# Biases and residual inside the FFN products by a scaled diagonal, group 1's operand in halves, shorter inverse roots, and row copies on ScalarE

## The chip, the cores and the metric

One Trainium2 chip with 8 cores. Every core runs the same program on its own four of the 32 sequences; nothing is exchanged. A core has TensorE (PE, with its weight loads PEld), VectorE (DVE), ScalarE (ACT), GpSimd (POOL) and SyncE (SP), which here only issues transfers. The metric is the device time in us of the slowest core. All times below are us unless marked otherwise.

## What is computed

x and the context are 32 x 64 x 512. Cut to what matters:

```
q = layernorm(x, axis=-1) @ Wq;   k = ctx @ Wk;   v = ctx @ Wv          # per column of 512, 8 heads of 64
q = softmax over the 64 of a head * 64**-0.5;   k = softmax over the 512 columns
out = Wo @ (k v^T applied to q) + bo
x = x + out / max(norm(out), 1e-12) * g * 8
h = layernorm(x) * gamma + beta
h = fake_quant(h) @ fake_quant(w1).T + b1;   h = gelu(h)
h = fake_quant(h) @ fake_quant(w3).T + b3
return x + h
# fake_quant(a): s = max(max|a| over the row / 127, 1e-8);  round(a / s) * s
```

## The kernel before, in words

A core has four sequences b = 0..3 of 64 channels by 512 columns. Until the attention's end it works a sequence at a time, then in two groups g of two sequences, each a tile of 128 rows by 512: group 0 is sequences 0 and 1, group 1 sequences 2 and 3.

Per sequence PE makes eight **guard** products (L1065, 512 columns), whose row maxima DVE takes (`maximum`, L698 and L700) as the shift of the exponentials; `k_row` and `q_rows` turn the maxima into operand rows. Then come eight **logits** blocks (L1103/L1104 for k, L1106/L1107 for q), each two accumulating products: one on the stack `cS`/`qS` (the value in fp32r on the upper 64 rows, what the rounding left on the lower 64, so 128 rows in all) and one on `cA`/`qA`, which holds the rounded 64 rows once more and the shift rows. ScalarE takes the exponentials (L478). `kv` (L1118) multiplies exponentials and values in plain fp32, `m_rows` (L1130) applies the output projection with its bias row `bo`, `m_normalise` (L716) writes `Mblk`, and `attend` (L1148) makes four blocks of 128 columns, which DVE divides (L732) and POOL, for the last blocks DVE, adds over the heads. Squares, a sum and an inverse root (`rsqrt`: a shifted-integer seed, a cubic step and a Newton step) give the norm, `normalise` applies it, and `residual_transpose` (L1178) brings a group's rows into bank X.

The feed-forward part of a group is a chain: residual sum (`x1`, L809), statistics, inverse root, `z` (L818, L821), largest value (L830), scale and inverse, rounding (`first_round` on ScalarE for group 0, L837 on DVE for group 1), four transposes on PE (L1195), the copy to bf16 on ScalarE (L509, two per operand), four or eight products (L1213), scaling by row and column (L853), the bias b1 (POOL L352 for group 0, DVE L842 for group 1), gelu, and the same again with w3, to which the residual plus b3 is added at the end (POOL L357, DVE L840). The weights are quantised along the way: largest values (L757), scale and inverse on DVE, `weight_rows` on POOL, `weight_transposes` on PE, copies to bf16 on ScalarE. `keep_warm` (L1225) issues products of zeros.

Each engine runs a written list in order: `POOL_STEPS` for POOL, and the calls at the end of each engine's function for the others. SyncE's list is in order too. In it stand eight copies within the chip's memory (`aux_rows`, L227), each of which waits until ScalarE has written `cS` or `qS`; whatever stands behind one waits with it. The buffer `x_rows` holds the four x blocks and later w3, so w3 is issued only after POOL's `q_lo3`.

Of the kernel before, what the change touches and what calls it, by code (L numbers as in the profile page):

```python
# [37 lines left out]
CUBIC = 0.375 ** 0.5  # L38

WARM_MATMULS = 9  # L40
# [12 lines left out]
    "warm", "magic", "neg_magic", "identb", "wk_lo0", "q_sel", "g8", "ident16",  # L53
# [4 lines left out]
    ("weight", 0), ("k_row", 3), ("q_rows", 3), ("residual", 0), ("weight", 1), ("weight", 2), ("weight", 3),  # L58
    ("residual", 1), ("scales", 1), ("ffn_in", 0), ("ffn_out", 0), ("ffn_in", 1), ("ffn_out", 1),
]  # L60
P_OF = {"p0": (0, 1), "p1": (1, 2), "p2": (2, 4)}
RSQRT = ["w", "seed", "sq0", "cubic", "poly", "y0", "wy", "half", "y1"]
# [3 lines left out]
         ["x1", "bn", "aggr", "x1g", "z", "amax1", "s1", "inv1", "round1", "u_0", "u_1", "ub_0", "ub_1", "top_0", "top_1", "amax2",  # L66
          "s2", "inv2", "round2", "f_0", "f_1", "out_0", "out_1"]]

FFN_FROM = {"u_1": "round1", "ub_0": "u_0", "ub_1": "u_1", "top_0": "ub_0", "top_1": "ub_1", "f_1": "round2", "out_0": "f_0",
            "out_1": "f_1"}  # L70
# [5 lines left out]
def build(nc, x2, c2, ctxT, xg, wq2, wk2, wv, woT, bo, g2, rowsB, w1, w3, out):  # L76
# [14 lines left out]
    with ExitStack() as es:  # L91
# [27 lines left out]
        x_rows, cin = sb("x_rows", [P, NB, N]), [sb(f"cin{b}", [P, N]) for b in range(NB)]  # L119
        xin = [x_rows[:, b, :] for b in range(NB)]  # L120

        fw_raw = [sb("fw_raw", [P, FO, N]), x_rows]
# [72 lines left out]
        def rs_at(k, name):  # L195

            return RSQRT.index(name) + (0 if k[0] == "n" else 1)

# [72 lines left out]
        def _(pool):  # L271
# [113 lines left out]
            wq_lo()  # L385
            wk_lo1()
            q_lo(1)
            c_lo(2)
            q_n(2)
            q_lo(2)  # L390
            q_n(3)
# [1035 lines left out]
```

## Time and profile before

| | us |
|---|---|
| median of 3 runs (105.2 to 106.58) | 106.53 |
| the profiled execution | 105.95 |
| its span, core 1, the slowest | 104.2 |
| spans of the eight cores | 98.5 to 104.2 |
| PE / DVE / POOL / ACT busy on core 1 | 91.8 / 79.5 / 50.7 / 47.9 |

The span runs from a core's first to its last instruction; what lies around it makes 1.75 in this execution. PE's busy time includes the warming products, and products overlap, so a busy PE is not a PE at its peak. The window rows further down give busy time per engine with the number of instructions in brackets; a row of a timeline gives start, length, engine, line, operation, output and input, and in square brackets the idle time ahead of it and what ended that.

### The profile page before, as it was taken

Reading aid. Unit: us, or ns where it says so; the run is one execution under the profiler, and the core shown is the slowest. Engines: PE = TensorE matmul, PEld = TensorE weight load, DVE = VectorE, ACT = ScalarE, POOL = GpSimd, SP = SyncE. Lnnn points to the kernel's source line nnn. Section 1 sums busy time; section 2 is a strip of 40 time slices with the busy share of each in tenths; the row PEclk is TensorE's granted clock in tenths of the full one; section 3 lists DMA queues with packets and bytes.
Section 4 is the critical chain, followed back from the end, with each engine's and each line's share of the span. In section 5 each row is a group of like instructions: output and inputs, shape, how many; then the busy total and the mean of one; then the engine's idle time right before and its main releaser. Section 6 shows DMA issues by size and latency. Waiting matters only on the chain.

```text
span 104.2 us, 1663 instructions; the slowest of 8 cores (98.5 to 104.2 us)
## 1 busy us (share of the span) xinstructions
PE 91.8 (88%) x543; PEld 56.8 (55%) x543; DVE 79.5 (76%) x238; ACT 47.9 (46%) x81; POOL 50.7 (49%) x71
## 2 busy tenths in 40 slices
PE   5939999989999999995799999998996795995990
PEld 1213374547675876861567777587863352443450
DVE  1527795999899969945969749669999998976860
ACT  4222039844835697413227845444144907055410
POOL 7895000689300289998376592264891000193040
PEclk9999999999999999999999999999999999999999
DMA  2899950767100020799800000000000000000005
GB/s 73 181 197 289 345 176 0 195 135 305 79 0 0 0 50 0 220 307 259 314 16 0 3 0 6 0 0 0 0 3 0 0 6 0 0 0 0 0 13 189
DMA packets 3818, 8.76 MB, mean 84 GB/s; under 512 B 610, under 2 KB 1122, under 8 KB 3426
## 3 DMA queue, kind: packets, MB, share of 16 engines
q1 hardware_dynamic: 3810, 8.66, 28.9%
q8 instruction: 4, 0.07, 0.3%
q14 instruction: 4, 0.03, 0.1%
HBM read 7.09 MB, written 0.52 MB: 73 GB/s over the span
## 4 chain that ended last, share of the span: by engine, by line
PE 44%; DVE 23%; DMA 15%; issue 5%; POOL 4%; ACT 4%; SPq 1%; DVEq 1%; POOLq 0%
DMA x_rows<-w 7%; PE U L1148 7%; PE G L1118 7%; PE A L1065 6%; PE G L1225 5%; DMA wk_raw<-wk 4%; DMA Aext<-bo 4%; PE U L1225 3%; PE B L1106 3%; DVE V L732 3%; PE B L1103 2%; POOL qS L315 2%; PE B L1104 2%; PE B L1107 2%; PE G L1130 2%
## 5 line engine op out<-in xcount | busy, mean ns | idle before, releaser
L1148 PEld LDWEIGHTS U<-Mblk,Eq 128*128 128x128 f32 x112 | 14.3, 190 | 5.9 <-DVE V L732 3.1
L1148 PE MATMUL U<-Mblk,Eq 128*128 128x130 f32 x112 | 15.1, 277 | 2.2 <-DVE V L732 1.8
L1225 PE MATMUL U<-warm 128*128 128x512 bf16 x63 | 15.9, 380 | 0.1
L1118 PE MATMUL G<-Ek,cT 128*65 128x512 f32 x32 | 15.9, 594 | 0.0
L478 ACT ACTIVATE Ek<-B 128x512 f32<-128x512 f32 x16 | 9.4, 594 | 8.0 <-PE B L1104 7.7
L698 DVE TENSOR_REDUCE nmk<-A 128x1 bf16<-128x512 f32 x16 | 10.7, 681 | 1.9 <-PE A L1065 1.7
L322 POOL TENSOR_TENSOR t<-V 128x512 f32<-128x512 f32 x6 | 7.6, 1272 | 9.1 <-DVE V L732 8.9
L478 ACT ACTIVATE Eq<-B 128x512 f32<-128x512 f32 x16 | 9.3, 598 | 5.7 <-PE B L1107 5.3
L1225 PE MATMUL G<-warm 128*128 128x512 bf16 x24 | 10.4, 577 | 1.3 <-DVE magic L858 1.3
L700 DVE TENSOR_REDUCE nmq<-A 128x8 bf16<-128x512 f32 x16 | 10.5, 680 | 0.6 <-PE A L1065 0.4
L1065 PE MATMUL A<-cS,wkS 128*128 128x512 f32 x16 | 8.8, 572 | 1.7 <-ACT wkS L437 1.7
L732 DVE TENSOR_TENSOR V<-U,rs 128x512 f32<-128x512 f32 x14 | 9.6, 687 | 0.3
L1225 PEld LDWEIGHTS U<-warm 128*128 128x128 bf16 x63 | 5.9, 98 | 6.3 <-issue 1.0
L300 POOL TENSOR_TENSOR cS<-cin,cS 64x512 fp32r<-64x512 f32 x3 | 3.8, 1276 | 9.6 <-DVE nmr L690 9.4
L1103 PE MATMUL B<-wkS,cS 128*128 128x512 f32 x16 | 8.3, 520 | 0.0
L1106 PE MATMUL B<-qS,wqS 128*128 128x512 f32 x16 | 7.6, 476 | 0.0
L1065 PE MATMUL A<-wqS,qS 128*128 128x512 f32 x16 | 7.3, 485 | 0.0
L725 DVE RECIPROCAL rs<-U 128x8 f32<-128x8 f32 x14 | 2.8, 203 | 5.7 <-PE U L1148 5.6
L352 POOL TENSOR_TENSOR cin<-cin,ffn_rows 128x512 f32<-128x512 f32 x1 | 1.3, 1268 | 12.2 <-DVE cin L853 12.2
L309 POOL TENSOR_SCALAR qn<-x_rows,ry_p,nmr 64x512 f32<-64x512 f32 x3 | 2.3, 776 | 9.1 <-DVE nmr L690 8.8
L1225 PEld LDWEIGHTS G<-warm 128*128 128x128 bf16 x24 | 2.9, 138 | 6.9 <-issue 5.6
L1107 PE MATMUL B<-qA,wqA 72*128 72x512 f32 x16 | 6.3, 397 | 0.0
(157 smaller groups left out, 185.1 us busy)
## 6 DMA issues: line engine op xcount, KB each, us to landing
cin<-c SPq DMA_DIRECT2D x4, 256.0 KB, 5.3
x_rows<-x SPq DMA_DIRECT2D x4, 256.0 KB, 7.5
fw_raw<-w SPq DMA_DIRECT2D x1, 1024.0 KB, 6.1
x_rows<-w SPq DMA_DIRECT2D x1, 1024.0 KB, 7.8
ffn_rows<-rowsB SPq DMA_DIRECT2D x1, 1024.0 KB, 9.6
cT<-ctxT SPq DMA_DIRECT2D x1, 520.0 KB, 7.9
cA<-cS SPq DMA_DIRECT2D x4, 128.0 KB, 5.5
qA<-qS SPq DMA_DIRECT2D x4, 128.0 KB, 2.5
```

The source lines that it names most:

```text
L322: ins = pool.tensor_tensor(t1[:, :, :, :], V[hf][:, :, 0:4, :], V[hf][:, :, 4:8, :], ALU.add)
L478: act.activation(dst, B[n % 2][:, :], ACT.Exp).then_inc(exp_a, 1)
L698: ins = dve.tensor_reduce(nmk[:, b, n, GUARD:KK], guard_bank(i), AX, ALU.max, negate=True)
L700: ins = dve.tensor_reduce(nmq[:, b, n - 4, GUARD:KQ], guard_bank(i).rearrange("p (h d) -> p h d", h=H), AX, ALU.max, negate=True)
L732: dve.tensor_tensor(V[j // 2][:, j % 2, :, :].rearrange("p (q h) c -> p q h c", q=NP), u_buffer(b, j)[:, :].rearrange("p (q s) -> p q s", ...
L1065: pe.matmul(guard_bank(i), lhsT, rhs, start=True, stop=True).then_inc(guard_t, 1)
L1103: pe.matmul(bank, cS[b][:, cols], wkS[:, :], start=True, stop=False)
L1106: pe.matmul(bank, wqS[:, cols], qS[b][:, :], start=True, stop=False)
L1107: last = pe.matmul(bank, wqA[:, cols], qA[b][:, :], start=False, stop=True)
L1118: last = pe.matmul(G[0:KK, :], cT[:, b, j, :], Ek[b % 2][:, j, :], start=j == 0, stop=j == NJ - 1)
L1148: last = pe.matmul(bank[:, q * UW:q * UW + MW], Eq[b][:, q, j * P:(j + 1) * P], Mblk[b % 2][:, q, :], start=True, stop=True)
L1225: pe.matmul(bank[:, 0:512], warm[:, 0:P], warm[:, :], start=True, stop=True)
```

## The change

1. **Row copies.** The eight transfers `aux_rows` are gone. ScalarE writes `cA` and `qA` itself (`c_again`, `q_again`), by the same operation as for the stack, on 64 rows.
2. **Buffers and queue.** w3 goes to the context's buffer (now one tile `c_rows`), and waits for the context's copies; `u` and `f` lie in `x_rows`. The row `g` moves from the second place of SyncE's list to the 16th, `xr1` forward.
3. **Inverse roots.** A polynomial of fourth degree in y*y*w, in Horner form, replaces the cubic and the Newton step: 7 operations for one column (9 before), 8 for `p2` (9), 7 for the blocks `n` (8).
4. **Biases and residual.** A diagonal matrix of a group's row inverses (`diagonal`, ScalarE) times the bias row divided by the column scales (`b1s`, POOL), or times the residual likewise (`xs`, POOL), opens the accumulation in PSUM (`ffn_bias`, fp32). The scaling after the products restores both. The adds `ub`, `out` on DVE and `ub0`, `out0` on POOL are gone. The column inverses come by four transposes and a copy for each weight (`weight_inverses`, `inverses_copy`).
5. **Group 1's operand** is rounded and transposed in halves; ScalarE copies the first half to bf16, DVE the second (`tr`).
6. **Order.** The lists of all engines are new, with other counts of warming products (11 instead of 9 at the start), and the table for gelu is loaded before the weight copies, not between them.

The core of the diff:

```diff
-            sp.dma_start(g8[:, :], g2).then_inc(g_in, 16)
...
-            aux_rows(0, c_hi, cS, cA, cA_in)
...
+            sp.dma_start(g8[:, :], g2).then_inc(g_in, 16)
             sp.dma_start(fw_raw[0][:, :, :], w1).then_inc(w_in[0], 16)
-            aux_rows(3, q_hi, qS, qA, qA_in)
-            sp.wait_ge(pool_done, pool_at(f"q_lo{NB - 1}"))
+            sp.wait_ge(c_lo0_v, 1)
+            sp.wait_ge(pool_done, max(pool_at(f"c_lo{b}") for b in range(1, NB)))
+            for b in range(NB):
+                sp.wait_ge(c_hi[b], 1)
+                sp.wait_ge(c_again_a[b], 1)
             sp.dma_start(fw_raw[1][:, :, :], w3).then_inc(w_in[1], 16)
...
+            def first_bias_scaled():
+                step("b1s")
+                pool.wait_ge(ffn_in, 16)
+                pool.wait_ge(rsw_a[0], 1)
+                pool.tensor_tensor(b1s, rsw[0], b1B[:, :], ALU.mult).then_inc(pool_done, 1)
...
+            def residual_scaled(g):
+                step(f"xs{g}")
+                pool.wait_ge(rsw_a[1], 1)
+                pool.tensor_tensor(x1b[g][:, :], x1b[g][:, :], rsw[1], ALU.mult).then_inc(pool_done, 1)
...
+            def c_again(b):
+                act.wait_ge(c_in[b], 16)
+                act.activation(cA[b][0:C, :], cin[b][0:C, :], ACT.Copy).then_inc(c_again_a[b], 1)
...
+            def diagonal(g, i):
+
+                act.wait_ge(ffn_v[g], ffn_at(g, f"inv{i + 1}"))
+                act.wait_ge(kv_t, 3)
+                act.activation(diag[2 * g + i], ident[:, :], ACT.Identity, scale=inv[:, g, i:i + 1]).then_inc(diag_a[g], 1)
...
+                    elif name == "h3":
+                        ins = dve.scalar_tensor_tensor(t, e, c3, e, ALU.add, ALU.mult)
+                    elif name == "h2":
+                        ins = dve.scalar_tensor_tensor(t, t, c2, e, ALU.add, ALU.mult)
+                    elif name == "h1":
+                        ins = dve.scalar_tensor_tensor(t, t, c1, e, ALU.add, ALU.mult)
...
+                    elif name.startswith("tr"):
+                        i = half
+                        dve.wait_ge(hT_t[g], 2 * i + 2)
+                        ins = dve.tensor_scalar(hT[g][:, i, 2:4, :].rearrange("p j r -> p (j r)"), T_BANK[2].bitcast(F16), -ROUND16,
+                                                None, ALU.add)
...
+                pe.wait_ge(diag_a[g], i + 1)
+                width = N // (1 + g)
+                for half in range(1 + g):
+                    pe.matmul((B[1], A)[g][:, half * 512:half * 512 + width], diag[2 * g + i],
+                              (b1s, x1b[g][:, :])[i][:, half * width:(half + 1) * width], start=True, stop=False)
```

The order of SyncE's transfers before, from the x block of sequence 3 to w3 (`cA<-cS` and `qA<-qS` are the copies that wait for ScalarE):

```order
L246 DMA x_rows<-x2 128x512
L247 DMA cin2<-c2 128x512
L227 DMA qA0<-qS0 64x512
L249 DMA cin3<-c2 128x512
L227 DMA cA1<-cS1 64x512
L251 DMA Aext<-bo 1x64
L227 DMA qA1<-qS1 64x512
L227 DMA cA2<-cS2 64x512
L254 DMA fw_raw<-w1 128x2048
L227 DMA qA3<-qS3 64x512
L257 DMA x_rows<-w3 128x2048
```

and now:

```order
L245 DMA x_rows<-x2 128x512
L246 DMA xr1<-xg 128x512
L247 DMA c_rows<-c2 128x512
L248 DMA c_rows<-c2 128x512
L249 DMA Aext<-bo 1x64
L250 DMA g8<-g2 128x1
L251 DMA fw_raw<-w1 128x2048
L257 DMA c_rows<-w3 128x2048
```

The copies are gone, so `bo` and w1 stand directly behind the input blocks, and the first wait in the list is the one ahead of w3.

On PE, in group 1's second half of the feed-forward part, before (G is the bank of the transposes, A that of the products, `cin1` the gelu's output):

```order
L1213 MATMUL X<-wT1,hT0 128x512 x4
L1195 MATMUL G<-ident16,cin1 128x128 x4
L1225 MATMUL U<-warm 128x512 x5
L1213 MATMUL A<-wT1,hT1 128x256 x8
L1225 MATMUL U<-warm 128x512 x5
```

and now (the diagonals lie in `Ek0`, the scaled residual in `xr1`):

```order
L1277 MATMUL B1<-wT1,hT0 128x512 x4
L1243 MATMUL G<-ident16,x_rows 128x128 x2
L1243 MATMUL U<-ident16,x_rows 128x128 x2
L1261 MATMUL A<-xr1,Ek0 128x256 x2
L1289 MATMUL U<-warm 128x512
L1277 MATMUL A<-wT1,hT1 128x256 x8
```

The transposes are in two pairs, and the diagonal product and one warming product take the place of five warming products.

On DVE, around group 1's first rounding, before (`z1` is rounded in place; `cin0` is group 0's u):

```order
L853 SCALAR_TENSOR_TENSOR cin0<-X,sc,swB0 128x512
L832 TENSOR_SCALAR sc<-am 128x1
L834 RECIPROCAL inv<-sc 128x1
L837 TENSOR_SCALAR z1<-z1,inv 128x512
L830 TENSOR_REDUCE am<-cin0 128x1
```

and now:

```order
L893 SCALAR_TENSOR_TENSOR x_rows<-B1,sc,swB0 128x512
L882 TENSOR_SCALAR z1<-z1,inv 128x256 x2
L869 TENSOR_REDUCE am<-x_rows 128x1
L873 TENSOR_SCALAR hT1<-U 128x256
```

The scale and its inverse moved ahead of group 0's scaling, the rounding became two operations, and the copy of the operand's second half stands behind group 0's largest value.

## Rows read from the trace of the kernel before

**Rows 1.** The cores: us from first to last instruction, mean granted TensorE clock.
```profile
core 0: 98.5 us, clock 1.000
core 1: 104.2 us, clock 1.000
```

**Rows 2.** Windows, core 1: length, busy us of PE, PEld, DVE, ACT, POOL; PEclk; DMA.
```profile
6.96:15.07 8.11, 8.11 (x38) 4.04 (x39) 6.40 (x25) 1.50 (x3) 2.28 (x6) 1.00 0.92 287
15.07:72.38 57.31, 54.92 (x335) 37.22 (x333) 45.75 (x126) 32.02 (x56) 32.33 (x39) 1.00 0.29 86
72.38:104.20 31.82, 24.76 (x164) 14.36 (x164) 25.67 (x85) 11.82 (x20) 10.52 (x13) 1.00 0.05 17
```

**Rows 3.** The same columns for core 0, from its first logits product on.
```profile
11.77:66.73 54.96, 54.64 (x334) 37.40 (x333) 46.94 (x135) 32.15 (x56) 32.34 (x39) 1.00 0.34 106
66.73:98.50 31.77, 24.76 (x164) 14.37 (x164) 25.67 (x85) 11.79 (x20) 10.53 (x13) 1.00 0.05 17
```

**Rows 4.** Timeline of PE on core 1: start, length, line, operation, tiles, count.
```profile
1.27 4.02 PE L1225 MATMUL G<-warm 128*128 128x512 bf16 x9 [1.27 <-DVE magic L858]
...
6.96 1.19 PE L1065 MATMUL A<-cS,wkS 128*128 128x512 f32 x2 [1.68 <-ACT wkS L437]
...
11.42 2.21 PE L1225 MATMUL G<-warm 128*128 128x512 bf16 x6
```

**Rows 5.** Timeline of PE on core 0, the same columns.
```profile
6.13 0.71 PE L1065 MATMUL A<-cS,wkS 128*128 128x512 f32 x2 [1.01 <-ACT wkS L437]
...
8.49 1.47 PE L1225 MATMUL G<-warm 128*128 128x512 bf16 x6
```

**Rows 6.** Timeline of SyncE's DMA issues on core 1.
```profile
1.26 0.41 SPq L235 DMA_DIRECT2D g<-g  x1
...
22.11 0.59 SPq L254 DMA_DIRECT2D fw_raw<-w  x1
```

**Rows 7.** Chain that ended last on core 1: start, length, what.
```profile
19.38 3.73 DMA Aext<-bo
...
29.10 0.90 PE U L1148 x8
...
30.00 0.86 PE G L1118 x2
...
31.32 0.23 PE A L1065
...
40.12 7.78 DMA x_rows<-w
```

**Rows 8.** Timelines of DVE, PE and ACT on core 1 in the middle stage.
```profile
28.38 1.28 DVE L757 TENSOR_REDUCE fw_am<-fw_raw 128x1 f32<-128x512 f32 x2
...
50.10 1.16 PE L1148 MATMUL U<-Mblk,Eq 128*128 128x130 f32 x8 [1.76 <-DVE V L732]
...
33.40 0.62 ACT L451 ACTIVATE cS<-cin 128x512 fp32r<-128x512 f32 x1
```

**Rows 9.** Timeline of DVE on core 1 in the feed-forward part.
```profile
84.36 0.74 DVE L809 SCALAR_TENSOR_TENSOR x<-X,g,xr 128x512 f32<-128x512 f32 x1
...
90.86 1.40 DVE L837 TENSOR_SCALAR z<-z,inv 128x512 f32<-128x512 f32 x1
...
95.30 0.75 DVE L842 TENSOR_TENSOR cin<-cin,ffn_rows 128x256 f32<-128x256 f32 x2
...
97.63 0.49 DVE L837 TENSOR_SCALAR cin<-cin,inv 128x512 f32<-128x512 f32 x1
...
101.06 0.75 DVE L840 TENSOR_TENSOR cin<-cin,xr 128x256 f32<-128x256 f32 x2
```

**Rows 10.** Timelines of POOL and ACT on core 1 in the feed-forward part.
```profile
90.71 1.27 POOL L352 TENSOR_TENSOR cin<-cin,ffn_rows 128x512 f32<-128x512 f32 x1 [12.17 <-DVE cin L853]
...
95.04 0.82 ACT L505 ACTIVATE cin<-cin,magic,inv 128x512 f32<-128x512 f32 x1 [1.36 <-DVE inv L834]
...
95.76 0.74 ACT L524 ACTIVATE cin<-cin 128x256 f32<-128x256 f32 x2
```

More of the change, by code:

```diff
@@ L1172, in weight_scales, with weight_inverses @@
                 last.then_inc(fs_t[i], 1)
+            def weight_inverses(i):
+                x_free(pe, "inverses", i)
+                pe.wait_ge(fw_v[i], len(FW_V))
+                for p in range(FO):
+                    last = pe.transpose(X[:, p * P:(p + 1) * P], fw_inv[:, i, p:p + 1].broadcast_to((P, P)), ident[:, :])
+                last.then_inc(fi_t[i], 1)
             def residual_transpose(g):
@@ L1185, in ffn_transpose @@
                 if g == 0:
-                    x_free(pe, "ffn_in", i)
-                    pe.wait_ge(const_v, const_at("ident16"))
                     pe.wait_ge(round_a, i + 1)
                 else:
-                    pe.wait_ge(ffn_v[g], ffn_at(g, f"round{i + 1}"))
-                if i and g == 1:
-                    pe.wait_ge(hT_a[g], 2)
-                t16 = T_BANK[g][:, 0:256].bitcast(F16)
-                for c in range(NJ):
-                    last = pe.transpose(t16[:, c * P:(c + 1) * P],
+                    pe.wait_ge(ffn_v[g], ffn_at(g, f"round{i + 1}_{part}"))
@@ L1241, in _ @@
             guard(0, 1)
+            keep_warm("start", 2)
+            guard(0, 2)
             keep_warm("start", 4)
-            guard(0, 2)
-            keep_warm("start", 2)
             guard(0, 3)
-            keep_warm("start", 6)
+            keep_warm("start", 5)
             k_row(0)
@@ L1264, in _ @@
+            guard(1, 1)
+            q_rows(0)
             kv(0, 3)
             keep_warm("head", 1)
-            guard(1, 0)
-            q_rows(0)
-            guard(1, 1)
-            m_rows(0)
-            guard(1, 2)
-            logits(0, 4)
-            guard(1, 3)
-            logits(0, 5)
-            keep_warm("head", 1)
-            logits(0, 6)
+            logits(0, 4)
+            guard(1, 2)
+            logits(0, 5)
+            guard(1, 3)
+            logits(0, 6)
+            m_rows(0)
@@ L1276, in _ @@
+            k_row(1)
             guard(1, 4)
-            k_row(1)
+            logits(0, 7)
             guard(1, 5)
-            logits(0, 7)
+            logits(1, 0)
             guard(1, 6)
-            logits(1, 0)
-            guard(1, 7)
             logits(1, 1)
             attend(0, 0)
+            logits(1, 2)
             kv(1, 0)
-            logits(1, 2)
+            logits(1, 3)
+            guard(1, 7)
+            kv(1, 1)
+            kv(1, 2)
+            attend(0, 1)
             guard(2, 0)
-            kv(1, 1)
@@ L1289, in _ @@
-            logits(1, 3)
             guard(2, 1)
             q_rows(1)
-            kv(1, 2)
-            attend(0, 1)
+            kv(1, 3)
+            attend(0, 2)
+            guard(2, 2)
             logits(1, 4)
-            guard(2, 2)
-            logits(1, 5)
             weight_scales(0)
             guard(2, 3)
-            attend(0, 2)
+            m_rows(1)
+            guard(2, 4)
+            logits(1, 5)
             logits(1, 6)
-            guard(2, 4)
-            kv(1, 3)
+            k_row(2)
@@ L1303, in _ @@
+            attend(0, 3)
+            logits(1, 7)
             guard(2, 5)
-            k_row(2)
-            logits(1, 7)
-            m_rows(1)
             guard(2, 6)
+            logits(2, 0)
+            attend(1, 0)
             guard(2, 7)
-            logits(2, 0)
-            attend(0, 3)
             logits(2, 1)
+            logits(2, 2)
+            kv(2, 0)
+            guard(3, 0)
             q_rows(2)
-            guard(3, 0)
-            kv(2, 0)
-            attend(1, 0)
-            logits(2, 2)
@@ L1317, in _ @@
             logits(2, 3)
             kv(2, 1)
+            attend(1, 1)
             guard(3, 1)
             guard(3, 2)
-            attend(1, 1)
+            weight_transposes(0, 0)
+            kv(2, 2)
+            logits(2, 4)
+            attend(1, 2)
             guard(3, 3)
-            kv(2, 2)
+            logits(2, 5)
+            weight_inverses(0)
+            guard(3, 4)
             kv(2, 3)
-            attend(1, 2)
-            logits(2, 4)
-            guard(3, 4)
-            weight_transposes(0, 0)
```

609 lines of the change are left out of this document (320 added, 289 removed), and 12 rows, old and new, of the table POOL_STEPS.

## The prediction

> **What bounds the kernel now.** I read the list of cores first. Core 1 sets the end at 104.2, while core 0 needs 98.5 for the same program [rows 1]. The window tables say where they part. The stretch from the first product of the last sequence's attention to the end is 31.8 on both [rows 2, 3]. The stretch before it, from the first logits product, takes 57.3 on core 1 and 55.0 on core 0, with PE busy for 54.9 of it and DVE for 46: PE sets its pace. The rest is the start: core 1 reaches its first logits product at 15.07, core 0 at 11.77.
>
> So there are three stages. **Start:** on core 1 nine warming products took 4.02, that is 0.45 each, which for 512 columns is the 1.2 GHz level (although the clock column reads 1.00); PE then idled 1.68, and its first pair of guard products took 1.19 [rows 4]. Six warming products later took 2.21, the first of them still slow. On core 0 PE idled 1.01, the pair took 0.71 and the six took 1.47 [rows 5]: the 2.4 GHz level held from 6.13 on. The 3.3 between the cores is mostly this clock. **Middle:** the chain of waits shows two transfers on the path, the bias row of the output projection (3.73, issued at 19.38 behind copies that SyncE sends when ScalarE is done) and w3 (7.78, issued at 40.12) [rows 7]. The second held DVE and through it PE for 1.76 [rows 8]. **Feed-forward:** group 1's row chain on DVE, ScalarE and PE, from its residual sum at 84.36 [rows 9] to the output transfer, 19.8.
>
> **The change, stage by stage, on core 1.**
>
> Start. The row for g no longer stands in front of the weights of k on SyncE's queue, so those leave 0.41 sooner, with one gap 0.46 [rows 6]. Eleven warming products of 0.447 end at 1.27 + 4.9 = 6.2, where nine ended at 5.3, and the first guard product comes at 6.96 − 0.46 = 6.5: PE's idle time falls from 1.68 to 0.3, less than core 0's 1.01 after which the clock was high. Two warming products stand ahead of the third guard product instead of four, and then four instead of two. I take core 0's 11.77, plus what core 1's first product lags it (6.96 − 6.13 = 0.83), less 0.46: first logits product at 12.1. Best: 11.3, core 0's own with the 0.46. Worst: the clock stays low as on core 1 now, 15.07 − 0.46 less one warming product of 0.43, 14.2.
>
> Middle. What PE has to do between these marks: a guard product or one of the two products of a logits block costs 0.23 to 0.24, one of 512 columns in plain fp32 (kv) 0.86, an attention block 0.90 [rows 7]. 28 guards make 6.6, 64 products of logits blocks 15.0, 16 kv products 13.8, 12 attention blocks 10.8, the small ones (rows, m, scales, transposes) some 5.5 and five warming products 1.1: 52.8. So core 1 idles 4.5 in this stage and core 0 2.2. The change adds four transposes for the inverse scales (about 0.47) and takes one warming product (0.22). It takes both late transfers off the path: the bias row now waits for nothing on ScalarE, and w3 goes into the context's buffer, which is free after the copies of the context, not after the last q operand; I expect it issued near 30 instead of 40.12, so that 7.78 later it is in before DVE asks. That is worth at most core 1's excess, 57.3 − 55.0 = 2.3. ScalarE takes over eight copies of 64 rows. One of 128 rows takes 0.62 and a scaled one 0.82 [rows 8, 10]; four of each are 5.8, on an engine busy for 32 of 57, so I cost them at nothing, because the products behind attention blocks cover them; uncovered they cost the 5.8. With the earlier q operand (its inverse root is two dependent steps shorter, and its sum no longer waits for two others) I let a third of the remaining 2.2 close: 55.0 + 0.25 − 0.75 = 54.5. Bounds: 53.5, where almost no idle time is left, and 57.3, where ScalarE gives back what the transfers free.
>
> Feed-forward. Entry: three fewer small operations in the roots and the gelu table loaded while PE attends, −0.2. First rounding of group 1: as one operation it took 1.40, and 0.49 the second time. The difference is POOL, which ran an add from 90.71 to 91.98 [rows 9, 10]; the rounding ended 0.28 behind it. Now POOL has three or four operations of 1.27 ready there (the residual and its scaled form for both groups), so the first half waits for one and the second half may wait for the next. I take +0.3: the same wait, a split and a worse place. Bounds: −0.9 if the halves slip between, +1.3 if both wait in full. The bias adds (0.75 for two on DVE) leave the path, but gelu then waits for ScalarE's rounding of group 0 (0.82) and its new diagonal, which stood almost beside it already: −0.3. Largest value, scale and inverse: one step less in the chain, −0.2. Second rounding in halves, −0.15. Operand: half on ScalarE (0.42), half on DVE, instead of two on ScalarE, −0.4. The diagonal product costs 0.86 on PE in fp32, like a kv product [rows 7]; 0.45 of it lies beside the operand's copy, so +0.4. The residual adds at the end, 0.75 [rows 9], are gone: −0.75. Sum −0.2 + 0.3 − 0.3 − 0.2 − 0.15 − 0.4 + 0.4 − 0.75 = −1.3, so 30.5. Bounds 29.4 and 31.6.
>
> A rule of the Trainium skill speaks against this part: in VectorE: DVE Perf Modes, section Two Vector instructions with no wait between them, the second SBUF read interface is shared with GpSimd, for two-input and two-port operations. The row of 1.40 agrees with that; taken strictly, both halves of the rounding wait, and the stage would be 31.5.
>
> **Sum.** 12.1 + 54.5 + 30.5 = 97.1, against 104.2: −7.1. The profiled execution took 105.95, so 98.9; from the median of the runs, 106.53, it gives 99.4. I forecast 99.2.
>
> **Rivals.** (1) The clock stays low on one core. The metric is the slowest of eight, and the clock's rise differs between cores by 3 us now [rows 4, 5], so one unlucky core is enough. Against it: PE has next to no idle time before the guards. It gives 14.2 for 12.1, so 101.3. (2) The middle gives its gain back: ScalarE's copies stand ahead of exponentials that PE waits for, or the third context block lands late and everything queued behind its copy with it. 57.3 for 54.5: 102.0. For it: ScalarE's queue is in order, and its copy of block 3 now precedes q's. Against it: it is idle for 25 of 57. (3) Both, 104.1, about no change. (4) Everything closes: 11.3 + 53.5 + 29.4 = 94.2, so 96.4. (5) Slower: w1. DVE's first maximum over w1 stands ahead of the sums of sequence 0 that its attention needs. Before, w1 was issued at 22.11 and DVE read it at 28.38 [rows 6, 8], just in time; now it is issued at about 8, behind 3.7 MB. DVE comes to it at about 21: 28.38, less 3.0 for the start, less some 4 for the maxima and the normalising that it stood behind. Each us of lateness beyond that costs one. It would have to land after 21 + 7.1 + 2.1 = 30 to make the kernel slower by 2%; at 35 it gives 106. Against it: the start moved 287 GB/s [rows 2], at which 4.7 MB are in by 20. The adds that leave POOL (group 0's) were not last on any path, and I gave them no gain.
>
> **Chances.** Forecast 0.58, clock 0.15, middle 0.11, all closes 0.06, both 0.06, slower 0.04. About 2% (2.1 us) can be told from no change here. Faster than 104.4 are the first four: 0.90. Within 2%: 0.06. Slower: 0.04. The range runs from 96.6 to 102.6 and leaves out the last two cases and most of the fourth.
>
> **What would show it.** Right: the first guard pair takes about 0.7 on every core; the first logits product comes near 12; no transfer stands in the chain between 20 and 50; the last sequence's attention starts near 66.6; from there to the end 30.5; the adds of 0.75 are gone and diagonal products of 0.86 stand in their place. Wrong: core spans still spread by 5, exponentials that wait for copies, a rounding half of over 1 us, or DVE waiting for w1.

## The result, and the profile after

The changed kernel takes **100.26 us** (median of 4 runs, 100.16 to 100.47), the kernel before 105.89 us on the same chip (4 runs, 105.2 to 106.58): a ratio of 0.947, 95% interval 0.939 to 0.956. Forecast were 99.2 us and a range of 96.6 to 102.6. The profiled execution took 100.18 us, with a span of 98.5 us on core 3. Some executions of any of these kernels come out longer than the rest, over 1.5% above the kernel's fastest or with one die behind: the times in the table under Experiments are medians over all executions, the ratios leave the long ones out, and the profiled executions of b_w3own and a_warm9 are long ones.

The list of cores comes first, as before (core, span, mean granted clock):

```profile
core 3: 98.5 us, clock 1.000
...
core 6: 97.7 us, clock 1.000
core 7: 97.9 us, clock 1.000
```

[rows 1] had 98.5 and 104.2 us for two cores of one program. Now all eight lie between 97.7 and 98.5 us: what was won is the lag of the slow cores, and the best core of before, core 0, has gained next to nothing at the end (98.5, now 98.3). On it the feed-forward stage is 0.9 us shorter, but the middle is 0.65 us longer (55.80 for 55.15, from the start of the first logits product on PE's timeline). POOL's part in that comes further down. The window table of core 3 (columns as in [rows 2]), cut at the same marks:

```profile
5.84:12.28 6.44, 5.36 (x37) 3.01 (x38) 4.94 (x13) 2.02 (x5) 3.59 (x6) 1.00 0.95 302
12.28:67.56 55.28, 54.74 (x337) 36.68 (x336) 48.33 (x130) 36.52 (x64) 38.94 (x42) 1.00 0.26 83
67.56:98.50 30.94, 28.61 (x180) 17.51 (x180) 25.26 (x80) 13.21 (x23) 9.56 (x12) 1.00 0.05 18
```

The marks stand at 12.28 for 15.07, the middle stage at 55.28 for 57.31, the feed-forward stage at 30.94 for 31.82: 2.8 + 2.0 + 0.9 = 5.7 us. ScalarE is busy for 36.5 us in the middle, where it was 32.0, and POOL for 38.9, where it was 32.3. The start on PE (timeline of core 3, answering to [rows 4]):

```profile
1.27 4.15 PE L1289 MATMUL G<-warm 128*128 128x512 bf16 x11 [1.27 <-DVE magic L898]
5.84 0.73 PE L1099 MATMUL A<-cS,wkS 128*128 128x512 f32 x2 [0.42 <-DVE cS L703]
...
11.03 0.93 PE L1298 MATMUL U<-wo_raw,wv_raw 64*64 64x64 f32 x16 [0.90 <-DMA wo_raw<-woT]
```

The guard pair takes 0.73 for 1.19. A wait of 0.90 for the output projection's weights stands ahead of the first logits product, and the chain that ended last on this core begins with their transfer:

```profile
3.60 7.29 DMA wo_raw<-woT
```

What SyncE issues on that core, the rows that answer to [rows 6] (w1, then w3):

```profile
9.21 0.73 SPq L251 DMA_DIRECT2D fw_raw<-w  x1
30.98 0.33 SPq L257 DMA_DIRECT2D c_rows<-w  x1
```

w1 leaves at 9.21 instead of 22.11, w3 at 30.98 instead of 40.12, and on none of the eight cores does an instruction wait for either. In place of the transfers of [rows 7], POOL stands in the chain:

```profile
30.76 2.08 POOL qn L306
33.08 1.28 POOL qS L312
34.47 0.78 POOL fw_raw L343
35.34 2.08 POOL qn L306
37.66 1.29 POOL t L319
...
47.57 0.42 ACT sq L519
47.99 0.49 ACT Ek L487
48.48 1.01 ACT wT L497
49.53 0.65 PE X L1213 x4
```

From 30.8 to 47.6 us POOL releases the chain. The longest piece is the normalisation of q, 2.08 us for 64x512, a shape that takes 0.78 in the old form (rows with the experiment on it). Behind POOL's part the square of sequence 0 starts on ScalarE, and behind that in ScalarE's order an exponential. In the feed-forward stage, DVE and POOL on core 3, answering to [rows 9, 10]:

```profile
79.17 0.75 DVE L846 SCALAR_TENSOR_TENSOR x<-X,g,xr 128x512 f32<-128x512 f32 x1 [0.31 <-PE X L1220]
85.33 0.75 DVE L893 SCALAR_TENSOR_TENSOR x_rows<-B,sc,swB 128x512 f32<-128x512 f32 x1
85.99 2.28 DVE L882 TENSOR_SCALAR z<-z,inv 128x256 f32<-128x256 f32 x2
90.09 0.92 DVE L893 SCALAR_TENSOR_TENSOR x_rows<-A,sc,swB 128x256 f32<-128x256 f32 x2 [0.76 <-PE A L1277]
92.50 0.62 DVE L882 TENSOR_SCALAR x_rows<-x_rows,inv 128x256 f32<-128x256 f32 x2
95.28 0.92 DVE L893 SCALAR_TENSOR_TENSOR x_rows<-A,sc,swB 128x256 f32<-128x256 f32 x2 [0.69 <-PE A L1277]
```

```profile
84.17 1.27 POOL L361 TENSOR_TENSOR xr<-xr,Ek 128x512 f32<-128x512 f32 x1 [2.81 <-ACT Ek L507]
85.52 1.27 POOL L356 TENSOR_TENSOR xr<-x,ffn_rows 128x512 f32<-128x512 f32 x1
86.86 1.26 POOL L361 TENSOR_TENSOR xr<-xr,Ek 128x512 f32<-128x512 f32 x1
```

The same two half roundings take 0.62 at 92.50, with POOL idle, and 2.28 at 85.99, where POOL runs adds from 85.52 to 86.79 and from 86.86 to 88.12. The length is 2.28 or 2.29 on all eight cores. PE transposes the first half at 87.08 and the second at 88.38, each 0.3 us behind the end of one add. All additions at the end are gone: behind the last scaling, which ends at 96.20, stand only the output transfer and warming products.

PE's timeline ahead of the last products shows the diagonal product on the path:

```profile
93.26 0.27 PE L1243 MATMUL U<-ident,x_rows 128*128 128x128 f16 x2
93.39 1.10 PE L1261 MATMUL A<-xr,Ek 128*128 128x256 f32 x4
94.33 0.38 PE L1289 MATMUL U<-warm 128*128 128x512 bf16 x1
94.54 1.04 PE L1277 MATMUL A<-wT,hT 128*128 128x256 bf16 x8
```

### The profile page after: what moved, and what is told of

Its sections match the earlier page's. It is cut to its first block, busy times and chain, and to the rows that moved or that the text cites. A ratio compares the mean times of both kernels' runs of the same rounds, so it can differ in the third digit from the quotient of the medians.

```text
span 98.5 us, 1716 instructions; the slowest of 8 cores (97.7 to 98.5 us)
## 1 busy us (share of the span) xinstructions
PE 92.9 (94%) x563; PEld 58.6 (59%) x563; DVE 80.2 (81%) x226; ACT 54.3 (55%) x93; POOL 56.6 (58%) x72
## 4 chain that ended last, share of the span: by engine, by line
PE 52%; POOL 16%; DVE 13%; DMA 7%; issue 6%; SPq 3%; ACT 2%; POOLq 0%; DVEq 0%
PE U L1289 10%; PE G L1152 8%; DMA wo_raw<-woT 7%; PE U L1182 7%; POOL qn L306 4%; PE A L1099 3%; POOL fw_raw L343 3%; PE B L1140 3%; POOL t L319 3%; POOL qS L312 3%; PE B L1141 2%; PE A L1261 2%; PE B L1137 2%; DVE nmq L737 2%; PE B L1138 2%
## 5 line engine op out<-in xcount | busy, mean ns | idle before, releaser
L735 DVE TENSOR_REDUCE nmk<-A 128x1 bf16<-128x512 f32 x16 | 10.7, 682 | 1.1 <-PE A L1099 0.9
L1289 PE MATMUL G<-warm 128*128 128x512 bf16 x24 | 7.8, 461 | 1.3 <-DVE magic L898 1.3
L306 POOL TENSOR_SCALAR qn<-x_rows,pmv,ry_p 64x512 f32<-64x512 f32 x3 | 6.5, 2158 | 4.2 <-DVE ry_p L681 4.0
L1099 PE MATMUL A<-cS,wkS 128*128 128x512 f32 x16 | 7.3, 496 | 0.6 <-DVE cS L703 0.4
L297 POOL TENSOR_TENSOR cS<-c_rows,cS 64x512 fp32r<-64x512 f32 x3 | 4.1, 1371 | 6.5 <-ACT cS L450 6.4
L1137 PE MATMUL B<-wkS,cS 128*128 128x512 f32 x16 | 7.6, 473 | 0.0
L1138 PE MATMUL B<-wkA,cA 65*128 65x512 f32 x16 | 6.3, 393 | 0.0
L356 POOL TENSOR_TENSOR xr<-x,ffn_rows 128x512 f32<-128x512 f32 x2 | 2.5, 1268 | 6.4 <-DVE x L846 6.3
L1289 PEld LDWEIGHTS G<-warm 128*128 128x128 bf16 x24 | 2.4, 114 | 5.2 <-issue 3.1
## 6 DMA issues: line engine op xcount, KB each, us to landing
fw_raw<-w SPq DMA_DIRECT2D x1, 1024.0 KB, 11.5
```

The lines of the kernel that those rows point to most:

```text
L306: pool.tensor_scalar(qn[C:P, :], xin[b][C:P, :], pmv[C:P, b, 0:1], ry[f"p{k}"][C:P, b - k:b - k + 1], ALU.subtract, ALU.mult).then_inc(poo ...
L735: ins = dve.tensor_reduce(nmk[:, b, n, GUARD:KK], guard_bank(i), AX, ALU.max, negate=True)
L1099: pe.matmul(guard_bank(i), lhsT, rhs, start=True, stop=True).then_inc(guard_t, 1)
L1137: pe.matmul(bank, cS[b][:, cols], wkS[:, :], start=True, stop=False)
L1289: pe.matmul(bank[:, 0:512], warm[:, 0:P], warm[:, :], start=True, stop=True)
```

## Experiments

Twelve kernels were run. One table reads all of them: the time (the kernel before took a median of 106.78, 106.06 and 106.00 us beside the three groups of four: b_warm11 to b_three; b_four, a_qn, a_poolwait and a_best; the other four. So kernels of different groups are compared by their ratios or by their stages), and over the eight cores of the profiled execution the start of the first logits product, the length from there to the last sequence's attention, and the stage from there to the end. The starts are those of PE's timeline, which lie up to 0.35 us ahead of the chain's marks used so far.

```
kernel       time    ratio [95%]           first         middle        feed-forward
before       105.89                        11.6 to 14.7  55.0 to 58.2  31.8
changed      100.26  0.947 [0.939, 0.956]  11.2 to 11.9  55.2 to 56.0  30.9 to 31.1
b_warm11     105.84  0.996 [0.990, 1.003]  11.5 to 13.7  55.0 to 58.4  31.8 to 32.0
b_glate      103.25  0.981 [0.977, 0.985]  10.7 to 11.9  55.6 to 58.5  31.8 to 32.0
b_w3own      104.92  0.993 [0.986, 1.000]  12.1 to 15.2  55.0 to 57.2  31.8 to 32.0
b_three      102.44  0.974 [0.964, 0.984]  11.1 to 11.9  55.0 to 57.1  31.8 to 32.0
b_four       105.49  0.989 [0.975, 1.003]  11.1 to 11.9  55.0 to 58.8  31.8 to 31.9
b_noadds     107.29  1.021 [1.011, 1.031]  11.6 to 15.3  55.0 to 60.6  31.5 to 31.6
a_warm9      100.71  0.959 [0.950, 0.968]  11.0 to 14.5  55.1 to 56.0  30.8 to 31.0
a_qn         101.44  0.949 [0.936, 0.961]  11.0 to 13.8  54.6 to 55.7  30.8 to 31.1
a_poolwait    99.40  (0.937, no interval)  11.0 to 11.8  55.2 to 56.5  29.4 to 29.6
a_noprod     100.47  0.960 [0.950, 0.970]  11.0 to 11.8  55.2 to 56.1  30.4 to 32.3
a_best        98.19  0.926 [0.918, 0.935]  11.0 to 12.4  54.6 to 56.0  29.4 to 29.6
a_best2       97.21  0.928 [0.921, 0.935]  11.0 to 11.9  54.6 to 55.3  28.9 to 29.0
```

**Two more warming products, alone** (b_warm11).

```diff
-WARM_MATMULS = 9
+WARM_MATMULS = 11
```

> The kernel before with one edit: 11 warming products ahead of the first guard product in place of 9 (11 take 4.1 to 4.9 us in the changed kernel, 9 took 4.0 before). Theory A (at the start, the clock is what was gained: cores whose TensorE went idle for 1.7 us between the last warming product and the guard pair ran that pair at the lower level, 1.19 us, and reached the first logits product at 15.07 instead of 11.77): the idle time before the guard pair shrinks by about 0.9 us on every core, the pair takes 0.7 us on all or nearly all, the first logits product stands at 11.8 to 12.5 on all of them, and the time falls by about 3 us, to 102.5 to 103.5. Theory B (the earlier transfer of wk is what the start gained, or most of the 5.6 us lies in the middle and the feed-forward stage): the two products change nothing, guard pairs of 1.19 stay on the same share of cores, and the time stays within 0.5 us of 105.9.

The guard pair took 0.70 or 0.71 us on all eight cores, though PE had been idle for up to 1.79 us before it (timeline of PE, core 7):

```profile
7.17 0.70 PE L1065 MATMUL A<-cS,wkS 128*128 128x512 f32 x2 [1.79 <-ACT wkS L437]
```

With nine it took 1.0 us or more on 17 of 24 cores (the kernel before, b_w3own and b_noadds). So the clock part of theory A holds. The first logits products come by 12.6 on seven cores; core 4, which waited 1.22 us for the output projection's weights, has 13.7. Yet the time fell by only 0.4%, which its interval does not tell from nothing, for 3 us in theory A: what arrives early now waits for the weights. DVE on core 7, the slowest:

```profile
27.24 1.28 DVE L757 TENSOR_REDUCE fw_am<-fw_raw 128x1 f32<-128x512 f32 x2 [1.72 <-DMA fw_raw<-w]
46.15 1.28 DVE L757 TENSOR_REDUCE fw_am<-x_rows 128x1 f32<-128x512 f32 x2 [2.16 <-DMA x_rows<-w]
```

The first is w1, the second w3. The spans agree: the four cores that wait for w3 for 1.2 us or more end at 101.2 to 102.5 us, the other four at 98.3 to 99.8.

**g's transfer late** (b_glate).

```diff
-            sp.dma_start(g8[:, :], g2).then_inc(g_in, 16)
             sp.dma_start(wk_raw[:, :], wk2).then_inc(wk_in, 16)
...
             sp.dma_start(Aext[C:KK, 0, 0:C], ...).then_inc(bo_in, 16)
+            sp.dma_start(g8[:, :], g2).then_inc(g_in, 16)
```

> The kernel before with the transfer of g (0.41 us of issuing on SP) moved from second place to just after bo, and g's scaling on VectorE moved from the start to behind the second normalisation; still 9 warming products. Theory A: wk lands up to 0.4 us earlier, so TensorE's idle time ahead of the guard pair shrinks from 1.7 to about 1.3 us on core 1's kind; that may or may not be short enough to keep the higher level, so the time falls by 0.4 us (nothing but the shift) up to 3 us (clock kept). Theory B (the order of transfers is the whole gain of the start): the time falls by 2.5 us or more, by itself. Below 0.3 us neither the place of g nor the shift matters.

VectorE's scaling of g moved back in its list with it. This gave 1.9%, within A's span. Every core had its first logits product by 11.9 us, although three guard pairs still took 1.2 us: with wk earlier, the first pair may be slow and the products behind it are fast again at once. Here too the weights took part of it back: DVE waited 1.3 to 2.2 us for w1 on six cores and 0.8 to 1.9 us for w3 on six.

**w3 in its own buffer, bo earlier** (b_w3own).

```diff
-        fw_raw = [sb("fw_raw", [P, FO, N]), x_rows]
+        fw_raw = [sb(f"fw_raw{i}", [P, FO, N]) for i in range(2)]
...
+            sp.dma_start(Aext[C:KK, 0, 0:C], ...).then_inc(bo_in, 16)
             sp.dma_start(cin[2][:, :], c2[2]).then_inc(c_in[2], 16)
...
             sp.dma_start(fw_raw[0][:, :, :], w1).then_inc(w_in[0], 16)
+            sp.dma_start(fw_raw[1][:, :, :], w3).then_inc(w_in[1], 16)
...
-            sp.wait_ge(pool_done, pool_at(f"q_lo{NB - 1}"))
```

> The kernel before with w3 in a buffer of its own, its transfer issued right behind w1's without a wait, and bo's transfer ahead of the last two context blocks; the eight row copies stay DMA transfers. This takes the two waits for transfers out of the middle (3.73 us for bo and 7.78 us for w3 in the chain of before) without the copies on ScalarE. Theory A (the middle stage's 57.3 against 55.3 us is those waits): the middle stage falls by 1.5 to 2.5 us on core 1's kind, the time by about 2 us, to 103.5 to 104.5, and no transfer stands in the chain between 20 and 50 us. Theory B (the cover of the middle was enough, the gain there came from the new order of instructions and from the clock that was low for longer): the time stays within 0.5 us, and other waits take the place in the chain.

The wait for w3 is gone on every core, w1's stays (0.6 to 2.5 us on five cores). The middle stage fell from at most 58.2 to at most 57.2 us, the time by 0.7%, about a third of what A expected and at the edge of its interval.

**All three** (b_three).

> The kernel before with all three edits: 11 warming products, g late, w3 and bo off the path. Theory A: the parts add up, start 3 us and middle 2 us, so 100.5 to 101.5 us, all cores within 1 us of each other; what then separates it from the changed kernel (100.26) is the feed-forward stage's 0.9 us, partly offset by GpSimd's slow normalisation in the changed one. Theory B: what the single edits gave does not add up, and the time stays above 102.5 us.

The time is 102.44 us, above A's span and just below where B began, and one wait is left, for w1, on seven of eight cores (0.9 to 2.4 us). SyncE and DVE on core 4, the slowest:

```profile
19.68 0.44 SPq L255 DMA_DIRECT2D fw_raw<-w  x1
```

```profile
27.30 1.28 DVE L756 TENSOR_REDUCE fw_am<-fw_raw 128x1 f32<-128x512 f32 x2 [2.36 <-DMA fw_raw<-w]
```

The row copies stand ahead of w1 on SyncE, and each waits for ScalarE. In the changed kernel nothing of that kind stands there and w1 leaves at 9.21.

**And w1 ahead of the row copies** (b_four).

```diff
             sp.dma_start(cin[2][:, :], c2[2]).then_inc(c_in[2], 16)
-            aux_rows(0, q_hi, qS, qA, qA_in)
             sp.dma_start(cin[3][:, :], c2[3]).then_inc(c_in[3], 16)
+            sp.dma_start(fw_raw[0][:, :, :], w1).then_inc(w_in[0], 16)
+            aux_rows(0, q_hi, qS, qA, qA_in)
             aux_rows(1, c_hi, cS, cA, cA_in)
...
-            sp.dma_start(fw_raw[0][:, :, :], w1).then_inc(w_in[0], 16)
```

The lines are against b_three.

> The kernel before with 11 warming products, g late, bo ahead of the last two context blocks, w3 in a buffer of its own, and as a fourth edit w1's transfer issued ahead of the row-copy transfers that SP waits for (before, SP issued it at 22.11 us behind four of them; in the changed kernel at 9.21). With three of the edits the time was 102.4 us, and on seven of eight cores VectorE stood waiting for w1 at 25.5 to 27.3 us, for 0.4 to 2.4 us. Theory A (the row copies' cost was their place ahead of w1 on SP, not the copies): the waits for w1 vanish, the middle stage comes to 55.0 to 55.7 us on every core as in the changed kernel, and the time to 100.8 to 101.5 us, which is the changed kernel's plus the 0.9 us that its feed-forward stage is shorter. Theory B (w1's transfer now collides with the row copies and the exponentials wait for these; only copies on ScalarE free both): the waits move to TensorE (transfers of qA or cA rows), the middle stage stays at 56 to 58 us on some cores, and the time at 102 us or more.

Theory B is right. No core waits for w1, but on cores 0 and 3 the row copy lands together with the w1 that is in transfer: on core 0 w1 was issued at 9.98 and landed 12.0 us later, the copy was issued at 14.04 and took up to 8.3, and PE waits for it (timeline of PE, core 0):

```profile
22.75 0.47 PE L1105 MATMUL B<-qS,wqS 128*128 128x512 f32 x1 [2.29 <-DMA qA<-qS]
...
24.30 0.99 PE L1105 MATMUL B<-qS,wqS 128*128 128x512 f32 x1
```

Behind the wait PE's products take 0.99 instead of 0.45 us, so the wait is paid twice; the middle is 58.7 and 58.8 us there and 55.0 to 56.1 on the other six (core 6, with 56.1, waited 0.93 us for the same copy). The changed kernel has its w1 as early and no such wait, with the copies on ScalarE. A place for w1 between these two, behind the first copies only, was not tried. What the copies on ScalarE are worth can only be bounded roughly: from b_three to the changed kernel the times fall by 2.2 us and the ratios by 2.8, of which 0.9 are the feed-forward stage. The 1.3 to 1.9 us left, with intervals of about 1 us on either side, hold the earlier w1 that the copies allow, and also the shorter roots, the new lists and POOL's other form.

**Nine warming products in the changed kernel** (a_warm9).

> The changed kernel with 9 warming products ahead of the first guard product in place of 11. In the kernel before, 11 of them put the guard pair at 0.70 us on every core and the first logits product at 11.5 to 13.7 us, but the time fell by only 0.4 us because VectorE then waited for w1 and w3. Here nothing waits for those. Theory A (two more are still needed, since wk's transfer ends at about 5.8 us and the warming products then at about 5.0): the guard pair takes 1.0 to 1.2 us on some cores, their first logits product comes at 12.5 to 14 us, and the time rises by 1 to 2 us, to 101.3 to 102.3. Theory B (the shorter idle time, 0.8 us longer than with 11, is short enough once wk comes earlier): the starts stay at 11.0 to 12.0 us and the time within 0.4 us of 100.3.

Between the theories. On six cores nothing changes; on cores 1 and 5 the pair takes 1.2 us and the first logits product comes at 12.7 and 14.5 us. The profiled execution was the longest of five, 102.26 us for 100.50 to 100.72 in the others, where no core's span went over 99.0, so a start like core 5's did not come up in these. The medians differ by 0.45 us, less than the intervals tell apart. On core 5 the pair had waited for wk, on core 1 it had not. The two products may be an insurance against such starts; that they shorten the usual execution is not shown.

**POOL's normalisation in the old form** (a_qn).

```diff
-                pool.wait_ge(rs_done[f"p{k}"], rs_at(f"p{k}", "y"))
+                pool.wait_ge(nmr_v, k + 1)
...
-                pool.tensor_scalar(qn[C:P, :], xin[b][C:P, :], pmv[C:P, b, 0:1], ry[...], ALU.subtract, ALU.mult)
+                pool.tensor_scalar(qn[C:P, :], xin[b][C:P, :], ry[...], nmr[C:P, b:b + 1], ALU.mult, ALU.add)
```

> The changed kernel with GpSimd's three normalisations of the query (blocks 1 to 3) back in the form times rstd plus shift, waiting for the shift; 2.08 to 2.32 us each in the changed kernel, 0.78 before. Theory A (the form costs GpSimd 1.4 us each and GpSimd stands in the chain from 30.7 to 47 us): each takes 0.8 us again, the first square's wait for Y falls by 2 us or more, and the middle stage by 0.3 to 0.8 us, the time by the same, to 99.5 to 100.0. Theory B (TensorE is busy for 54.7 of the middle's 55.3 us, so nothing is to be had there): GpSimd's rows shorten but the time stays within 0.2 us of the changed kernel's 100.26.

The same operation in the changed kernel and in this one (timelines of POOL, core 3 each), and what the square of sequence 0 waited for (ScalarE):

```profile
30.76 2.08 POOL L306 TENSOR_SCALAR qn<-x_rows,pmv,ry_p 64x512 f32<-64x512 f32 x1 [3.95 <-DVE ry_p L681]
```

```profile
29.58 0.78 POOL L306 TENSOR_SCALAR qn<-x_rows,ry_p,nmr 64x512 f32<-64x512 f32 x1 [4.14 <-DVE nmr L727]
```

```profile
43.77 0.42 ACT L519 ACTIVATE sq<-Y 128x256 f32<-128x256 f32 x1 [0.87 <-POOL Y L323]
```

0.78 for 2.08 us, and the square starts 32.8 us behind the first logits product instead of 35.6. The middle is 54.6 us on four cores and at most 54.8 on two more, where the changed kernel has 55.2 at best: 0.6 us. The time does not show it. In the profiled execution, on core 1, the weights of the output projection landed late (PE waited 2.50 us for them) and the first logits product came at 13.78; the four executions spread from 99.78 to 102.50. A median over the slowest of eight cores moves with such a landing; the stage on undisturbed cores does not.

**POOL's last two operations behind the rounding** (a_poolwait).

```diff
             residual_scaled(1)
+            pool.wait_ge(ffn_v[1], ffn_at(1, "round1_1"))
             residual_bias(0)
```

> The changed kernel with GpSimd's last two operations (group 0's residual plus bias and its scaling, 1.27 us each) held back until group 1's first rounding is done. Theory A (VectorE's in-place rounding waits for GpSimd's running operation, 2.28 us for two halves that take 0.62 us elsewhere): the two halves take 0.5 to 0.65 us, everything behind them starts earlier, down to the second half's transposes at about 87.0 instead of 88.38, and the feed-forward stage falls from 30.9 to about 29.8 us, the time to about 99.1. Theory B (the rounding's length hides behind ScalarE's GELU and the reductions of group 0): the halves are short but the stage stays above 30.6 us.

The two halves on DVE, core 3:

```profile
85.97 0.60 DVE L883 TENSOR_SCALAR z<-z,inv 128x256 f32<-128x256 f32 x2
88.61 0.92 DVE L894 SCALAR_TENSOR_TENSOR x_rows<-A,sc,swB 128x256 f32<-128x256 f32 x2 [0.65 <-PE A L1278]
```

0.60 us for 2.28 (0.60 or 0.61 on all eight cores), and from the rounding's start to group 1's first scaling 2.64 us for 4.10. The stage is 29.4 to 29.6 us on all eight cores, 1.45 less, more than theory A gave it. The four executions took 98.19 to 102.96 us, so it is the stage that shows the gain.

**Without the diagonal products** (a_noprod).

> The changed kernel without its four products by the diagonal (1.02 to 1.10 us of TensorE each, one per group and product); its output lacks both biases and the residual everywhere, all that prepares the operands stays. It measures what the products cost on the path. Theory A (three hide behind waits of VectorE, of the last one 0.5 us is on the path, between the transposes' end at 93.53 us and the last products' start at 94.54): the stage falls from 30.9 to 30.3 to 30.5 us, the time by 0.4 to 0.6. Theory B (all are on the path): the stage falls by 2 us or more. Theory C (nothing of them): by less than 0.15.

On cores 3 and 4 the stage is 30.4 us, 0.5 to 0.55 less: theory A. On the other six it is 31.2 to 32.3. The window tables of core 4 and of core 5 say why (PEclk is the last column but two):

```profile
87.00:92.00 5.00, 3.27 (x24) 1.99 (x24) 3.98 (x12) 3.14 (x7) 0.81 (x1) 1.00 0.00 0
```

```profile
86.00:91.00 5.00, 3.98 (x16) 2.16 (x16) 2.56 (x7) 1.92 (x4) 0.82 (x1) 0.52 0.00 0
```

On core 5 PE ran at the 1.2 GHz level from about 87 us, after idle times of 1.59 and 1.02 us; the eight products that take 1.04 us took 1.91. Core 4 had the same idle times (1.59 and 1.03) and kept the clock, so these alone don't decide it. The diagonal products thus also keep PE's clock up on most cores, besides costing 0.5 to 0.6 us once.

**Without group 1's additions** (b_noadds).

```diff
-            ffn(1, "u_1", "ub_0", "ub_1", "top_0", ...
+            ffn(1, "u_1", "top_0", ...
-            ffn(1, "f_0", "f_1", "out_0", "out_1")
+            ffn(1, "f_0", "f_1")
```

> The kernel before without group 1's four additions on VectorE (bias ahead of the GELU, residual ahead of the output; 0.75 us for each pair of halves); its output for the second group lacks the first bias, the residual and the second bias, and the first group is whole. It measures what taking these additions off VectorE is worth by itself. Theory A (the residual's pair is on the path in full, the bias pair is hidden because ScalarE starts the GELU only after its own rounding, at 95.76 us): the stage behind the last attention falls from 31.8 to 30.7 to 31.1 us on every core, the time by 0.7 to 1.1 us. Theory B (both pairs are on the path): the stage falls to 30.3 us, by the whole 1.5. Theory C (neither): it stays above 31.5.

The stage fell by only 0.25 us, to 31.5 to 31.6, on every core alike: by the stage theory C, though for a reason that none of the three names. The bias pair gave nothing (group 1's first maximum starts 23.9 us into the stage in both), as ScalarE's own rounding holds the GELU. The residual pair gave 0.7 us on DVE, but the end then hung on group 0's output: its addition on POOL ends at 102.30 and SyncE issues three transfers behind it (core 6):

```profile
101.04 1.26 POOL L356 TENSOR_TENSOR cin<-cin,xr 128x512 f32<-128x512 f32 x1 [4.65 <-DVE cin L852]
```

```profile
102.34 0.35 SPq L263 DMA_DIRECT2D out<-cin  x1
102.73 0.92 SPq L231 DMA_DIRECT2D out<-cin  x2
```

So the additions have to go in both groups for the end to move. That the time of this kernel rose is not explained by the edit: the middle of core 6 was 60.6 us, with 1.4 us of waiting for w1 and 3.1 for w3. Why transfers landed later here than in the kernel before stays open.

**Both repairs** (a_best), and **five warming products fewer besides** (a_best2).

> The changed kernel with both: GpSimd's normalisation in the old form and its last two operations behind group 1's first rounding. Theory A: both gains add, 0.3 to 0.8 us of the middle and 1.1 us of the feed-forward stage, so 98.3 to 98.9 us. Theory B: below 0.3 us in all, 100.0 us.

> The changed kernel with GpSimd's normalisation in the old form, its last two operations behind group 1's first rounding (these two gave 98.19 us and a feed-forward stage of 29.5), and five warming products fewer at the end where the next step waits for TensorE: 7 in place of 9 ahead of the second residual's transposes, 3 in place of 4 ahead of group 1's first products, none in place of 1 ahead of the last products of either group. Theory A (each removed product gives its 0.22 us, less where an operand lands later): the stage falls to 28.8 to 29.1 us, the time to 97.5 to 97.9. Theory B (the stretches behind lose their clock, or the steps wait for VectorE and ScalarE anyway): the stage stays at 29.4 or rises.

```diff
             weight_scales(1)
-            keep_warm("tail", 9)
+            keep_warm("tail", 7)
...
-            keep_warm("tail", 4)
+            keep_warm("tail", 3)
             ffn_matmul(1, 0)
...
-            keep_warm("tail", 1)
             ffn_matmul(0, 1)
...
-            keep_warm("tail", 1)
             ffn_matmul(1, 1)
```

98.19 and **97.21 us** (6 runs, 96.97 to 98.03). The second removal took another 0.55 us off the stage and cost no clock (1.00 on every core). Beside their own groups of the kernel before the two have the same ratio, 0.926 and 0.928, so this step is shown by the stage and not by the time. The gains of the repairs add up in the stages: 54.6 in the middle at best, 29.5 behind it. The slowest core of the last kernel, in windows:

```profile
11.92:66.51 54.59, 54.28 (x338) 37.27 (x338) 48.28 (x130) 37.03 (x64) 34.66 (x42) 1.00 0.25 84
66.51:95.50 28.99, 27.67 (x175) 16.92 (x175) 23.69 (x80) 13.11 (x23) 9.58 (x12) 1.00 0.05 19
```

PE is busy for 54.3 of 54.6 us in the middle: no idle time is left there to win. Whether its products could take less is not shown; the count in the prediction, 52.8 + 0.25, lies 1.2 us below that busy time.

## Why the prediction was right, and where it was off

**Start, 12.1 forecast, 12.28 measured.** The mechanism held in the main: every core's first logits product comes by 11.9 on the timeline, and no core keeps a slow clock past the guard pair. But that the number is this close is partly luck: the 12.28 is core 3's, which waited 0.90 us for the output projection's weights, a wait that the sum does not have; core 1, for which it was worked out, has 11.40 on the timeline, whose starts lie up to 0.35 ahead. And three of its reasons need a change. "The first guard pair takes about 0.7 on every core" missed: it took 0.86 to 1.19 us on cores 4 to 7, where it began at 5.84 to 6.07 with no idle time before it, and the pair's slowness cost nothing, as the products after it were fast. PE's idle time alone did not decide: eleven products with 1.79 us of idle time behind them kept the pair at 0.70, nine with 0.78 did not (b_noadds, core 7: 1.19), and nine with 1.99 did (the kernel before, core 3: 0.71). And "the 3.3 between the cores is mostly this clock" credits the clock with too much: with every pair fast, b_warm11's starts still spread from 11.5 to 13.7, while g's place alone, which the sum had at 0.46, brought every core to 10.7 to 11.9 with nine warming products and three slow pairs.

**Middle, 54.5 forecast, 55.28 measured.** Both transfers left the chain and none took their place, as forecast; rival 2 (ScalarE gives it back) did not come true with 4.5 us more work on ScalarE. The step that failed is "a third of the remaining 2.2 closes": the count of the change left out that POOL's normalisation is written in another form. It cost 1.3 us three times on an engine that then led the chain. With the old form the middle is 54.6 us on the timeline's marks, about the forecast (on core 3 it fell from 55.6 to 54.6; the chain's marks give up to 0.35 less). What I had undervalued is w1: I treated it only as a danger (rival 5), when its early issue was a part of the gain. With w1 still late, the three edits of b_three gave 2.8 us of the 4.7 that the changed kernel gains outside the feed-forward stage. The shorter inverse roots and the new lists had no run of their own.

**Feed-forward, 30.5 forecast, 30.94 measured.** The stage cut at four of group 1's steps on DVE, before and after. For the cut, this row of before belongs to [rows 9] (core 1):

```profile
94.45 0.48 DVE L853 SCALAR_TENSOR_TENSOR cin<-A,sc,swB 128x256 f32<-128x256 f32 x1 [0.83 <-PE A L1213]
```

```
stretch                                        before  changed  moved   forecast
stage start to the first rounding's start       18.48    18.43  -0.05   -0.2
first rounding to the first scaling's start      3.59     4.10  +0.51   +0.3 - 0.4 = -0.1
first scaling to the end of DVE's work           7.36     6.11  -1.25   -0.3 - 0.2 - 0.15 + 0.4 - 0.75 = -1.0
output transfer                                  2.39     2.30  -0.09   0
```

The step that failed is "the same wait, a split and a worse place": both halves waited in full, 2.28 for 1.40 us, so +0.9 for the +0.3 of the sum, inside the bound of +1.3 that I had named; without POOL in their way the second stretch is 2.64 us. The rule of the Trainium skill that I weighed there (VectorE: DVE Perf Modes, section Two Vector instructions with no wait between them) has the second SBUF read interface shared with GpSimd. By it both halves wait, if the rounding, which has one input, runs in a two-port mode, and the rows of 2.28 and 0.60 us agree; the stage stayed below the 31.5 us that I had worked out from it, as the other terms came out better. In the third stretch the diagonal product cost 0.5 to 0.6 us for my 0.4 (a_noprod), the residual additions could give their 0.75 only because both groups lost theirs, and the bias additions, forecast at −0.3, were worth nothing by themselves (both b_noadds). The other terms there were not measured apart; their sum came out better than forecast.

**The sum.** Forecast −7.1 us, measured 104.2 − 98.5 = −5.7. The missing 1.4 us are 0.2 of the start, 0.8 of the middle, where POOL's form cost 0.6 to 1.0, and 0.4 of the feed-forward stage, where the rounding cost 0.6 too much and the rest gave 0.2 back. The two misses in the terms are the two repairs, and the kernel with both lies at 98.2 us, one us below the forecast.

## What to carry to other kernels

A gain at the start of a queue of work is kept only if what arrives later arrives earlier too: before counting it, look for the next transfer that was just in time, and for what stands ahead of its issue. A large transfer can't simply be put ahead of small urgent ones, as they land together with it (b_four); moving the small ones to an engine with spare time frees the order. And whenever work is moved to POOL, ask which in-place operation of VectorE on SBUF runs at that moment on the path, and place POOL's next operation behind it.

## What the runs showed of the hardware

- On POOL, a tensor-scalar operation over 64x512 with two per-row scalars took 0.78 us as multiply then add and 2.08 as subtract then multiply (a_qn's rows; the per-row operands changed with the form, so the two are not told apart). On VectorE both forms take 0.55 us; the kernel before and the changed one, the same operation for sequence 0:

```profile
15.73 0.55 DVE L670 TENSOR_SCALAR qn<-x_rows,ry_p,nmr 64x512 f32<-64x512 f32 x1
```

```profile
13.71 0.55 DVE L707 TENSOR_SCALAR qn<-x_rows,pmv,ry_p 64x512 f32<-64x512 f32 x1
```

- Even a tiny VectorE operation with two SBUF inputs waited for POOL's running one. In the changed kernel, core 3, one over 128x4 that takes 0.16 us elsewhere:

```profile
57.61 1.25 DVE L669 SCALAR_TENSOR_TENSOR re_n<-ry_n 128x4 f32<-128x4 f32 x1
```

```profile
57.57 1.27 POOL L350 TENSOR_TENSOR Ek<-Ek,ffn_rows 128x512 f32<-128x512 f32 x1
```

- At the start PE's products took twice their time (0.45 us each for nine, [rows 4]) while the clock column read 1.00; after a longer wait in the feed-forward stage the column itself fell to 0.52. The level is read more safely from a product's duration.
